# QKV products as single fp32 matmuls, two copies of the QKV weights by layer, and table loads written into ScalarE's list

## The chip, the cores and the metric

The kernel runs on the 8 cores of one Trainium2 chip. The time is device microseconds (us) of the slowest core. Three runs of the kernel before gave 960.24, 962.32 and 964.82 us; the median is 962.32 us. One more execution was taken with the hardware profiler; it took 963.0 us, and every row in this document is from its slowest core, core 5, whose span from first to last instruction is 961.2 us.

## What is computed

A gated recurrence (LSTM, 1024 steps, width 256) runs over each of two sequences. Its output goes through six layers, and the input is added at the end. In each layer:

```
h = shift_tokens(x)                       # half of the columns one token back
q, k, v = split(h @ Wqkv)                 # 256 -> 3 * 1024, 16 heads of 64
q, k = l2norm and scale, rotary
x = softmax(8 q k^T, windows of 64) v @ Wo + x
x = (a * gelu(gate)) @ W2 + b2 + x        # a, gate = split(layernorm(shift_tokens(x)) @ W1 + b1)
```

All inputs and outputs are fp32.

## The kernel before

Each core owns a stretch of one sequence and works on it alone. **The LSTM stage** (`lstm_stage`, from line 209) cuts the sequence into 32 segments that run side by side, so it needs 72 steps. TensorE (PE) multiplies, ScalarE (ACT) takes the tanhs and VectorE (DVE) combines them. Meanwhile SyncE (SP) loads weights and constants (`prefetch`, line 1602), each behind a step. **The layer stage** (`layer_stage`, from line 563) works on 24 tiles of 128 tokens (`TILES`), in the order layer by layer. 22 of them ask for attention (`asks`); two, the first tile of the second and of the fourth layer, only give keys and values to the tile behind them.

The work is an order written out by hand. `passes` (line 706) goes over the asking tiles in *slots*. In a slot, tile x does attention and feed-forward, tile y (the next one) its QKV products, norms and rotary, p (the one before x) the last matmuls of its feed-forward, and k, where there is one, is the tile that only gives keys and values. Each engine has its own list for a slot (`slot`: PE line 1059, ACT line 1244, DVE line 1469, POOL line 831, SP line 742) and goes through it strictly in order, with waits on semaphores between the engines. There are 21 slots with both x and y, a first one with y alone and two behind the last y.

**QKV.** The weights of a layer are six pieces c of 256 x 512. `qkv(y, c, k)` (line 883) adds, for one half k of the 256 rows, the product of the tile with piece c into a PSUM bank. The operands are split into two float32r parts, x = x_high + x_low and w = w_high + w_low, and three matmuls of 128x512 are issued:

```python
for n, (x_part, w_part) in enumerate(((x_high, wq_high), (x_high, wq_low), (x_low, wq_high))):
    ins = nc.tensor.matmul(mm[bank(y, c)][:, :], x_part[:, place, k, :], w_part[:, c, k, :], ...)
```

A full tile has 12 such products. PE's list of a slot is, in short: `scores(x, 0)`, `turn_qk(x, 3)`, `w2_rows(p)`, the eight products of k if there is one, the four products of pieces 0 and 1 of y, `turn_p(x, 0)`, `scores(x, 1)`, `turn_p(x, 1)`, then attention with products of pieces 2 and 3 between, `wo_first`, `wo_last`, `qkv(y, 4, 1)`, `turn_stream(x)`, `turn_qk(y, 0)`, `qkv(y, 5, 1)`, `qkv(y, 4, 0)`, `turn_qk(y, 1)`, `turn_back(x)`, `turn_qk(y, 2)`, `w1_gate`, `w1_val`, `qkv(y, 5, 0)`.

**The splits.** The tile is split by ACT (`high_part`, line 190) and POOL (`low_part`, line 193). The weights are split by ACT (`split_high`, line 1559) and DVE (`split_low`, line 1566) out of a stage of four pieces that SP fills (`Pieces.load`, line 1543). The first layer's pieces are split in quarters within LSTM steps 16 to 43. For every later layer six pieces are split around the end of the layer before (`split_w`, lines 1140 and 1322), where the old piece is no longer read. Each load waits for the split that frees its place in the stage.

No load is written in the source; each is placed right before the first activation that needs it: before `gelu(x, 0)` (line 1242) and before `exp(x, 0, 0)` (line 1196).

Of the kernel before, what the change touches and what calls it, by code (L numbers as in the profile page):

```python
# [6 lines left out]
F32R = mybir.dt.float32r  # L7
# [5 lines left out]
P = 128  # L13
# [16 lines left out]
STAGES = 4  # L30
# [43 lines left out]

SPLITS, QUARTERS = 16, 4
# [97 lines left out]
class Shared:  # L173

    def __init__(self, nc, sb, sem, xa, edge, consts_in, CONSTS):
        self.nc, self.xa, self.edge, self.consts_in, self.CONSTS = nc, xa, edge, consts_in, CONSTS
        self.xb = sb("xb", [P, KT * (SPAN + 2)])
        self.x_high, self.x_low = (sb(name, [P, 3, KT, TILE], F32R) for name in ("x_high", "x_low"))
# [5 lines left out]
        self.high_done, self.low_done = Count(sem("high_done"), lambda tile: (1,)), Count(sem("low_done"), lambda tile: (1,))  # L185
# [4 lines left out]
    def high_part(self, tile):  # L190
        return self.nc.scalar.activation(self.x_high[:, tile.i % 3, :, :], self.shifted(tile.c), ACT.Identity)

    def low_part(self, tile):
        return self.nc.gpsimd.tensor_tensor(self.x_low[:, tile.i % 3, :, :], self.shifted(tile.c), self.x_high[:, tile.i % 3, :, :], ALU.subtract)
# [14 lines left out]
def lstm_stage(nc, block, sb0, sem0, steps_in, Wx, Wh, small_in_dram, shared, prefetch, pieces_of_w):  # L209
# [5 lines left out]
    with ExitStack() as ctx:  # L215
# [40 lines left out]
        blanked, ended, again_edged, again_high, again_low = sem("blanked"), sem("ended"), sem("again_edged"), sem("again_high"), sem("again_low")  # L256
# [27 lines left out]
        def _(pool):  # L284
# [25 lines left out]
            shared.high_done.wait(pool, TILES[0], 1)  # L310
            shared.low_done.inc(shared.low_part(TILES[0]))
            pool.wait_ge(flag_set, 1)
            apart_ = pool.value_load(flag[0:1, 0:1], min_val=0, max_val=1)
            with pool.If(apart_ > 0):
                shared.low_done.wait(pool, TILES[0], 1)
# [7 lines left out]
                pool.wait_ge(again_high, 1)  # L323
                shared.low_part(TILES[0]).then_inc(again_low, 1)
                pool.wait_ge(again_low, 1)

        @block.tensor
        def _(pe):
# [53 lines left out]
            with where_apart(nc, pe, apart_, past):  # L382
# [10 lines left out]
                pe.wait_ge(again_low, 1)  # L393

        @block.scalar
        def _(act):
# [26 lines left out]
            shared.high_done.inc(shared.high_part(TILES[0]))  # L423
            act.wait_ge(flag_set, 1)
            apart_ = act.value_load(flag[0:1, 0:1], min_val=0, max_val=1)
            with act.If(apart_ > 0):
# [7 lines left out]
                shared.high_part(TILES[0]).then_inc(again_high, 1)  # L434
                act.wait_ge(again_high, 1)

        @block.vector
        def _(dve):
# [64 lines left out]
            for t in range(STEPS):  # L503
# [7 lines left out]
                if t - SPLITS - QUARTERS in range(PIECES * QUARTERS):  # L511
                    pieces_of_w.split_low(dve, *divmod(t - SPLITS - QUARTERS, QUARTERS))
# [50 lines left out]
def layer_stage(nc, block, sb0, sem0, shared, consts, weights, dram, out):  # L563
# [3 lines left out]
    with ExitStack() as ctx:  # L567
# [3 lines left out]
        def sem(name):  # L571
# [3 lines left out]
        xa, xb, edge, zeros, x_high, x_low, kT, power, u = (shared.xa, shared.xb, shared.edge, shared.zeros, shared.x_high, shared.x_low,  # L575
                                                            shared.kT, shared.power, shared.u)
        high_done, low_done = shared.high_done, shared.low_done
        pieces_of_w, wo_, w1_, w2_, wo_in, w1_in, w2_in = weights
        Wo, W1, W2 = dram
        wq_high, wq_low = pieces_of_w.high, pieces_of_w.low  # L580
# [143 lines left out]
        def renewed(tile, late):  # L724

            if tile is None or not tile.last or tile.final:
                return []
            early = range(3) if TILES[tile.i + 1].asks else range(PIECES)
            return [c for c in range(PIECES) if (c not in early) == late]  # L730

# [3 lines left out]

        def ahead_of(l):

            return l * PIECES + STAGES
# [25 lines left out]
        def _(pool):  # L764
            def split_x(tile):

                high_done.wait(pool, tile, 1)
                low_done.inc(shared.low_part(tile))
# [976 lines left out]
```

## Time and profile before

| | |
|---|---|
| median of three runs | 962.32 us (960.24 to 964.82) |
| the profiled execution | 963.0 us |
| its span on the slowest core | 961.2 us (cores: 956.2 to 961.2) |
| mean granted TensorE clock | 0.988 on core 5, 0.988 to 0.995 on all |
| busy: PE matmul, weight loads | 842.8 us (88%), 680.0 us (71%) |
| busy: ACT, DVE, POOL | 653.6 us (68%), 639.5 us (67%), 464.1 us (48%) |
| DMA | 14.5% of 16 engines, 46 GB/s from HBM |

The share of PE is that of its records, whose ends are modelled and overlap the next start; the distance from start to start tells what a matmul really takes. In the table of groups, a line is that of the instruction, "out<-in" are the program's names, and "idle before" is how long the engine stood still before it. A plain fp32 matmul is recorded as two records, a float32r matmul as one.

### The profile page before, as it was taken

The page shows a single profiled execution, that of the slowest core. Times are in us where ns is not written, and L with a number is a line of the kernel's source. Part 1 is how long each engine was busy: PE and PEld are TensorE (multiplying, and loading weights), DVE is VectorE, ACT ScalarE, POOL GpSimd, SP SyncE. Part 2 cuts the span into 40 slices and gives each one's busy share as a digit, 9 for nine tenths or more (in the row PEclk, how much of TensorE's full clock was granted, in tenths as well). Part 3 has the DMA queues.
Part 4 walks back from the last instruction along what each step waited for, and adds up shares of the span by engine and source line. Part 5 has one row for each costly group of instructions (what it writes and reads, how often), then busy time and mean ns, then how long its engine had stood idle before and what let it go on. Part 6 is the DMA issues. An engine that isn't in the chain of part 4 may idle for free.

```text
span 961.2 us, 27919 instructions; the slowest of 8 cores (956.2 to 961.2 us)
## 1 busy us (share of the span) xinstructions
PE 842.8 (88%) x11207; PEld 680.0 (71%) x11207; DVE 639.5 (67%) x1611; ACT 653.6 (68%) x1813; POOL 464.1 (48%) x592
## 2 busy tenths in 40 slices
PE   6677777778899999999998999989999999999987
PEld 3455555555778777878877888768787778777866
DVE  3556665555666778676678666796778677867761
ACT  1334433332797788779787977887788778877882
POOL 1000011114555768765575556676656665666530
PEclk8999999999899999999999999999999999999999
DMA  5230111200000004220013300032102410121000
GB/s 142 91 98 25 56 60 47 80 19 3 1 2 1 2 1 133 61 78 3 1 40 120 112 2 1 10 124 106 34 2 89 146 36 2 45 103 37 6 8 6
DMA packets 11430, 46.45 MB, mean 48 GB/s; under 512 B 1440, under 2 KB 2720, under 8 KB 10016
## 3 DMA queue, kind: packets, MB, share of 16 engines
q1 hardware_dynamic: 11152, 44.43, 14.5%
q8 instruction: 91, 1.49, 0.6%
q14 instruction: 43, 0.35, 0.1%
q10 hardware_dynamic: 144, 0.18, 0.1%
HBM read 44.21 MB, written 0.39 MB: 46 GB/s over the span
## 4 chain that ended last, share of the span: by engine, by line
PE 43%; ACT 33%; DVE 13%; issue 7%; POOL 2%; DMA 2%; DVEq 0%; SPq 0%; POOLq 0%; ACTq 0%
ACT pr L1196 15%; PE st L1008 8%; PE mm L897 5%; PE ports L334 5%; PE st L984 4%; PE st L975 4%; PE tt L910 3%; ACT pT L1130 3%; ACT raw L1130 3%; ACT L1196 2%; PE dd L960 2%; PE vv L1008 2%; ACT state L404 2%; ACT sq L1156 2%; ACT tcell L412 2%
## 5 line engine op out<-in xcount | busy, mean ns | idle before, releaser
L794 POOL TENSOR_TENSOR turned<-raw,rotl 128x256 f32<-128x256 f32 x176 | 134.5, 784 | 153.6 <-issue 98.5
L897 PE MATMUL mm<-wq_high,x_high 128*128 128x512 f32 x280 | 125.9, 450 | 7.3 <-issue 3.3
L1196 ACT ACTIVATE pr<-st,nb,qn 128x128 f32<-128x128 f32 x264 | 118.2, 497 | 0.4
L897 PE MATMUL mm<-wq_low,x_high 128*128 128x512 f32 x280 | 111.9, 400 | 0.0
L897 PE MATMUL mm<-wq_high,x_low 128*128 128x512 f32 x280 | 111.7, 399 | 0.0
L303 POOL TENSOR_SCALAR xa<-hT 128x20 f32<-128x20 f32 x64 | 16.7, 291 | 196.1 <-DVE hT L477 196.1
L334 PE MATMUL ports<-wh,hT 128*32 128x128 f32 x1136 | 48.5, 280 | 57.1 <-DVE hT L477 52.6
L404 ACT ACTIVATE state<-ports 128x128 f32<-128x128 f32 x72 | 20.0, 278 | 114.2 <-PE ports L334 102.8
L334 PEld LDWEIGHTS ports<-wh,hT 128*32 128x32 f32 x1136 | 30.1, 109 | 89.7 <-issue 88.0
L805 POOL TENSOR_TENSOR qn<-ss,power 128x8 f32<-128x8 f32 x44 | 87.0, 1976 | 3.7
L346 PE MATMUL of_x<-wx,xs 128*32 128x256 f32 x1152 | 81.2, 390 | 4.9 <-DVE wx L487 4.3
L1335 DVE TENSOR_TENSOR qk<-raw,rotl 128x512 f32<-128x512 f32 x92 | 75.0, 816 | 14.9 <-ACT raw L1130 14.3
L805 POOL TENSOR_TENSOR kn<-ss,power 128x8 f32<-128x8 f32 x48 | 82.2, 1713 | 4.0
L1008 PE MATMUL st<-xnT,w 128*128 128x128 f32 (+1 forms) x616 | 77.9, 278 | 2.0 <-ACT xnT L1130 0.9
L1008 PEld LDWEIGHTS st<-xnT,w 128*128 128x128 f32 x616 | 72.3, 192 | 7.3 <-ACT xnT L1130 5.1
L1130 ACT ACTIVATE qT<-tt 128x512 f32<-128x512 f32 x44 | 26.3, 598 | 73.6 <-PE tt L910 72.1
L943 PE MATMUL pt<-ident,pr 128*128 128x128 f32 x352 | 56.4, 283 | 13.7 <-ACT pT L1130 10.7
L897 PEld LDWEIGHTS mm<-wq_high,x_high 128*128 128x128 f32 x280 | 53.7, 192 | 18.3 <-issue 6.8
L1156 ACT ACTIVATE sq<-mm 128x512 f32<-128x512 f32 x92 | 58.8, 639 | 10.0 <-PE mm L897 10.0
L1054 PE MATMUL pt<-u,w 128*128 128x128 f32 (+1 forms) x528 | 63.6, 275 | 2.2 <-DVE u L1440 2.2
L943 PEld LDWEIGHTS pt<-ident,pr 128*128 128x128 f32 x352 | 38.3, 141 | 37.3 <-DVE pr L1401 32.4
L1354 DVE TENSOR_TENSOR qk<-qk,turned 128x512 f32<-128x512 f32 x92 | 64.1, 697 | 0.4
(148 smaller groups left out, 2311.0 us busy)
## 6 DMA issues: line engine op xcount, KB each, us to landing
wq_stage<-in_Wqkv SPq DMA_DIRECT2D x36, 512.0 KB, 4.0
w<-in_W SPq DMA_DIRECT2D x5, 1408.0 KB, 6.6
wo<-in_Wo SPq DMA_DIRECT2D x5, 1024.0 KB, 5.7
w<-in_W SPq DMA_DIRECT2D x5, 768.0 KB, 4.2
w<-in_W SPq DMA_DIRECT2D x2, 704.0 KB, 4.2
wx<-in_Wx SPq DMA_DIRECT2D x2, 512.0 KB, 7.5
wh<-in_Wh SPq DMA_DIRECT2D x2, 512.0 KB, 12.0
wo<-in_Wo SPq DMA_DIRECT2D x2, 512.0 KB, 4.4
```

The costliest lines, as they stand in the source:

```text
L334: ins = nc.tensor.matmul(bank[j * QUAD:(j + 1) * QUAD, 0:cols.stop - cols.start], left(k), w[:, k, j, cols], start=False, stop=(k == KT - ...
L346: ins = nc.tensor.matmul(of_x[n % 2][q * QUAD:(q + 1) * QUAD, 0:4 * HC], xs[:, k, j % SEG, j // SEG:j // SEG + SEGS], wx[:, k, q, :], star ...
L794: ins = nc.gpsimd.tensor_tensor(dst[:, :, a, :], src[:, :, 1 - a, :], tab[:, :, a, :].broadcast_to([P, 8, HALF]), ALU.mult)
L805: norm_in.inc(nc.gpsimd.tensor_tensor(qn[:, y.b, hs] if c % 2 == 0 else kn[:, hs], ss[:, y.r, c, :], power[:, 0:8], ALU.pow))
L897: ins = nc.tensor.matmul(mm[bank(y, c)][:, :], x_part[:, place, k, :], w_part[:, c, k, :], start=(k == 1 and n == 0), stop=(k == 0 and n = ...
L943: last_ins = nc.tensor.transpose(columns(pt, n), pr[:, q % 2, n * TILE:(n + 1) * TILE], ident[:, :])
L1008: last_ins = nc.tensor.matmul(columns(bank, at)[:, lo:], w1[:, k, tile * P:(tile + 1) * P], xnT[:, k, lo:], start=(starts and k == 0), sto ...
L1130: return nc.scalar.activation(dst, src, ACT.Identity, **kw)
L1156: nc.scalar.activation(sq[:, bank(y, c), :], mm[bank(y, c)][:, :], ACT.Square)
L1196: ins = nc.scalar.activation(pr[:, q % 2, n * TILE:(n + 1) * TILE], columns(st_of[q], n), ACT.Exp, bias=nb[:, at:at + 1], scale=qn[:, x.b, ...
L1335: mul_done.inc(nc.vector.tensor_tensor(heads(qk[:, c, :]), heads(raw[:, c, :]), tab.broadcast_to([P, 8, DHEAD]), ALU.mult))
L1354: ins = nc.vector.tensor_tensor(qk[:, c, :], qk[:, c, :], turned[:, bank(y, c), :], ALU.add)
```

## The change

One fp32 matmul takes the place of the three float32r ones. The tile is copied once by ACT (`take_own`), with no second half on POOL. The weights of two layers lie side by side (`wq[:, l % 2]`); SP loads the piece of layer l + 2 into the place of layer l's when the last tile of layer l has used it, and nothing is split. SP's prefetches in the LSTM move to other steps. Three kinds of table loads are written out: Tanh ahead of everything, Gelu between `take_turned(y, 0)` and `take_turned(y, 1)`, Exp behind `gelu(x, 5)` and ahead of `take_v(y, 5)`; the automatic ones are gone. The diff, cut:

```diff
-        self.x_high, self.x_low = (sb(name, [P, 3, KT, TILE], F32R) for name in ("x_high", "x_low"))
+        self.x_own = sb("x_own", [P, 3, KT, TILE])
...
+    def take_own(self, tile):
+        return self.nc.scalar.activation(self.x_own[:, tile.i % 3, :, :], self.shifted(tile.c), ACT.Identity)
...
@@ lstm_stage, gpsimd
-            shared.high_done.wait(pool, TILES[0], 1)
-            shared.low_done.inc(shared.low_part(TILES[0]))
...
@@ lstm_stage, scalar
+            nc.scalar.preload_act_table(ACT.Tanh)
...
                 tanhs(first, t)
-                if t - SPLITS in range(PIECES * QUARTERS):
-                    pieces_of_w.split_high(act, *divmod(t - SPLITS, QUARTERS))
...
@@ lstm_stage, vector
-                if t - SPLITS - QUARTERS in range(PIECES * QUARTERS):
-                    pieces_of_w.split_low(dve, *divmod(t - SPLITS - QUARTERS, QUARTERS))
...
@@ layer_stage, sync
-                if y is not None and y.last and not y.final:
-                    for n in range(ahead_of(y.l + 1), min(ahead_of(y.l + 2), DEPTH * PIECES)):
-                        pieces_of_w.load(sp, n)
+                if y is TILES[0]:
+                    for c in range(PIECES):
+                        pieces_of_w.load(sp, 1, c)
+                if y is not None and y.last and y.l + 2 < DEPTH:
+                    for c in range(PIECES):
+                        pe_mm.wait(sp, y, c + 1)
+                        pieces_of_w.load(sp, y.l + 2, c)
...
@@ gpsimd, end of slot
-                for tile in behind(y):
-                    split_x(tile)
...
@@ qkv
-                        low_done.wait(pe, y, 1)
+                        own_in.wait(pe, y, 1)
                     if y.first or y.first_asks:
-                        pe.wait_ge(pieces_of_w.low_done, y.l * PIECES + c + 1)
+                        pieces_of_w.wait(pe, y.l, c)
...
-                for n, (x_part, w_part) in enumerate(((x_high, wq_high), (x_high, wq_low), (x_low, wq_high))):
-                    ins = nc.tensor.matmul(mm[bank(y, c)][:, :], x_part[:, place, k, :], w_part[:, c, k, :], start=(k == 1 and n == 0), stop=(k == 0 and n == 2))
+                ins = nc.tensor.matmul(mm[bank(y, c)][:, :], x_own[:, place, k, :], wq[:, y.l % 2, c, k * PIECE:(k + 1) * PIECE], start=(k == 1), stop=(k == 0))
...
@@ scalar
+            @asking
+            def exp_table(y):
+                nc.scalar.preload_act_table(ACT.Exp)
+
+            @feeding
+            def gelu_table(x):
+                nc.scalar.preload_act_table(ACT.Gelu)
...
                 square(k, 3)
-                split_w(x, slice(0, 1), late=True)
...
                 take_turned(k, 3)
-                split_w(x, slice(1, None), late=True)
                 take_o(x, 1)
-                split_w(y, slice(0, 2))
                 take_turned(y, 0)
+                gelu_table(x)
                 take_turned(y, 1)
...
                 gelu(x, 5)
+                exp_table(y)
                 take_v(y, 5)
-                split_w(y, slice(2, None))
                 mask_seed(y, 2)
...
@@ vector: the five calls of split_w are gone
...
@@ class Pieces
+        self.wq = sb("wq", [P, 2, PIECES, KT * PIECE])
+        self.landed = [[sem(f"wq{half}_in{c}") for c in range(PIECES)] for half in range(2)]
...
+    def load(self, eng, l, c):
+        eng.dma_start(self.wq[:, l % 2, c, :], self.dram[l, :, c * KT * PIECE:(c + 1) * KT * PIECE]).then_inc(self.landed[l % 2][c], 16)
...
@@ prefetch: QKV pieces behind steps 2 to 12, constants 14 to 20, Wo, W1, W2 24 to 44
-            for n in range(STAGES, PIECES + STAGES):
-                after_step(18 + 4 * (n - STAGES))
-                pieces_of_w.load(sp, n)
...
-                after_step(45 + 8 * n)
+                after_step(24 + 8 * n)
```

## Rows read from the trace of the kernel before

**Rows 1.** the page's chain that ended last, shares of the span by engine
```profile
PE 43%; ACT 33%; DVE 13%; issue 7%; POOL 2%; DMA 2%; DVEq 0%; SPq 0%; POOLq 0%; ACTq 0%
```

**Rows 2.** timeline of ACT, a slot in the layers: start us, us, instruction, [idle before]
```profile
566.83 1.28 ACT L1196 ACT_TABLE_LOAD   x1
...
568.13 0.46 ACT L1196 ACTIVATE pr<-st,nb,qn 128x128 f32<-128x128 f32 x1
...
572.14 0.60 ACT L1130 ACTIVATE pT<-pt 128x512 f32<-128x512 f32 x1
...
588.45 0.60 ACT L1130 ACTIVATE kT<-tt 128x512 f32<-128x512 f32 x1 [1.23 <-PE tt L910]
...
588.99 0.81 ACT L1130 ACTIVATE xnT<-pt,vecs 128x128 f32<-128x128 f32 x2
...
595.68 0.36 ACT L1242 ACTIVATE u<-st,vecs 42x128 f32<-42x128 f32 x1
...
596.07 0.60 ACT L1130 ACTIVATE vb<-mm 128x512 f32<-128x512 f32 x1
...
597.53 0.60 ACT L1130 ACTIVATE kT<-tt 128x512 f32<-128x512 f32 x1 [0.21 <-PE tt L910]
...
598.14 1.28 ACT L1196 ACT_TABLE_LOAD   x1
```

**Rows 3.** timeline of PE, the same slot
```profile
566.02 2.79 PE L1054 MATMUL pt<-u,w 128*128 128x64 f32 x24
...
568.62 0.48 PE L897 MATMUL mm<-wq_high,x_high 128*128 128x512 f32 x1
...
571.50 0.60 PE L943 MATMUL pt<-ident,pr 128*128 128x128 f32 x4
...
585.74 0.41 PE L994 MATMUL st<-ident,xb 128*128 128x128 f32 x2 [0.22 <-DVE xb L1320]
...
589.85 2.94 PE L1008 MATMUL st<-xnT,w 128*128 128x128 f32 x24
...
594.08 1.06 PE L1008 MATMUL dd<-xnT,w 128*128 128x128 f32 x8
```

**Rows 4.** groups by line and form, PE: records | busy us, mean ns | idle before
```profile
L897 PE MATMUL mm<-wq_high,x_high 128*128 128x512 f32 x280 | 125.9, 450 | 7.3 <-issue 3.3 <-POOL x_low L194 1.5 <-DVE wq_low L1569 1.4
...
L346 PE MATMUL of_x<-wx,xs 128*32 128x256 f32 x1152 | 81.2, 390 | 4.9 <-DVE wx L487 4.3 <-issue 0.6
...
L1008 PE MATMUL st<-xnT,w 128*128 128x128 f32 x560 | 71.0, 278 | 1.7 <-ACT xnT L1130 0.9
```

**Rows 5.** timeline of PE, a step of the LSTM
```profile
195.67 1.07 PE L346 MATMUL of_x<-wx,xs 128*32 128x256 f32 x16
```

**Rows 6.** timeline of ACT, change from the second to the third layer
```profile
471.32 1.28 ACT L1196 ACT_TABLE_LOAD   x1
...
503.96 1.28 ACT L1196 ACT_TABLE_LOAD   x1
...
518.57 2.07 ACT L1562 ACTIVATE wq_high<-wq_stage 128x1024 fp32r<-128x1024 f32 x2
...
536.30 1.28 ACT L1196 ACT_TABLE_LOAD   x1
```

**Rows 7.** timeline of PE, change from the first to the second layer
```profile
365.14 0.48 PE L897 MATMUL mm<-wq_high,x_high 128*128 128x512 f32 x1
...
382.11 0.66 PE L943 MATMUL pt<-ident,pr 128*128 128x128 f32 x4
```

**Rows 8.** chain in order of time, first slot of the layers
```profile
223.54 4.57 PE mm L897 x12
...
228.99 3.59 PE mm L897 x15
```

**Rows 9.** timeline of ACT, a step of the LSTM with a quarter split
```profile
91.73 0.40 ACT L1562 ACTIVATE wq_high<-wq_stage 128x256 fp32r<-128x256 f32 x1
...
93.37 0.28 ACT L404 ACTIVATE state<-ports 128x128 f32<-128x128 f32 x1 [1.24 <-PE ports L334]
```

More of the change, by code:

```diff
@@ L29 @@
 PIECES, PIECE = 6, 512
-STAGES = 4
 HG = 4
@@ L184, in __init__ @@
         self.cleared, self.x0_in = sem("layers_cleared"), sem("x0_in")
-        self.high_done, self.low_done = Count(sem("high_done"), lambda tile: (1,)), Count(sem("low_done"), lambda tile: (1,))
+        self.own_in = Count(sem("own_in"), lambda tile: (1,))
     def shifted(self, c):
         return own_columns(self.xa)[:, :, c * TILE:(c + 1) * TILE]
[L190 to L194, printed above, removed]
+    def take_own(self, tile):
+        return self.nc.scalar.activation(self.x_own[:, tile.i % 3, :, :], self.shifted(tile.c), ACT.Identity)
     def clear_edges(self, signal):
@@ L255, in lstm_stage @@
         wx_in, wh_in = [sem(f"wx_in{k}") for k in range(KT)], [sem(f"wh_in{k}") for k in range(KT)]
[L256 removed]
+        blanked, ended, again_edged, again_own = sem("blanked"), sem("ended"), sem("again_edged"), sem("again_own")
         bias_ready, wx_ready, cleared, bits_set = sem("bias_ready"), sem("wx_ready"), sem("cleared"), sem("bits_set")
@@ L314, in _ @@
             with pool.If(apart_ > 0):
-                shared.low_done.wait(pool, TILES[0], 1)
+                shared.own_in.wait(pool, TILES[0], 1)
                 with pool.Fori(0, SEGS - 1):
@@ L722, in layer_stage @@
         U_ORDER = [2, 3, 4, 5, 0, 1]
[L724 to L730, printed above, removed]
         def bank(y, c):
             return y.pieces.index(c) % 2
-        def ahead_of(l):
-            return l * PIECES + STAGES
         @block.sync
@@ L764, in _ @@
         def _(pool):
-            def split_x(tile):
-                high_done.wait(pool, tile, 1)
-                low_done.inc(shared.low_part(tile))
             @present
@@ L1130, in copy, with take_own @@
                 return nc.scalar.activation(dst, src, ACT.Identity, **kw)
-            def split_x(tile):
+            def take_own(tile):
                 if tile.l:
@@ L1136, in split_x @@
                 pe_mm.wait(act, tile, PIECES, back=3)
-                low_done.wait(act, tile, 1, back=3)
-                high_done.inc(shared.high_part(tile))
-            def split_w(tile, places, late=False):
-                for c in renewed(tile, late)[places]:
-                    pe_mm.wait(act, tile, c + 1)
-                    pieces_of_w.split_high(act, (tile.l + 1) * PIECES + c)
+                own_in.inc(shared.take_own(tile))
             @present
@@ L1289, in slot @@
                 for tile in behind(y):
-                    split_x(tile)
+                    take_own(tile)
                 gelu(x, 0)
@@ L1320, in at_edge @@
                 done.inc(nc.vector.tensor_scalar(before_edge(buf, 1), before_edge(buf, 1), edge[:, 1:2], None, ALU.mult))
-            def split_w(tile, places, late=False):
-                for c in renewed(tile, late)[places]:
-                    pieces_of_w.split_low(dve, (tile.l + 1) * PIECES + c)
             @present
@@ L1536, in __init__, with wait @@
     def __init__(self, nc, sb, sem, Wqkv):
[L1537 to L1572 removed]
+        self.dram = Wqkv
+        self.wq = sb("wq", [P, 2, PIECES, KT * PIECE])
+        self.landed = [[sem(f"wq{half}_in{c}") for c in range(PIECES)] for half in range(2)]
+    def load(self, eng, l, c):
+        eng.dma_start(self.wq[:, l % 2, c, :], self.dram[l, :, c * KT * PIECE:(c + 1) * KT * PIECE]).then_inc(self.landed[l % 2][c], 16)
+    def wait(self, eng, l, c):
+        eng.wait_ge(self.landed[l % 2][c], (l // 2 + 1) * 16)
 def build_program(nc, steps_in, Wx, Wh, small, Wqkv, qk_scales, Wo, W1, W2, layer_vecs, rotary, window_masks, edges, own_x,
```

67 lines of the change are left out of this document (13 added, 54 removed).

## The prediction, as it was put on record

> **What bounds the kernel now.** First I read the chain that ended last [rows 1]: PE and ACT share three quarters of it, so neither is the bound alone, and what matters is which of them arrives last at each meeting point. Then I read one slot on both engines. From one Exp table load to the next is 598.14 - 566.83 = 31.31 us [rows 2]; the slots away from a change of layer all lie between 31.0 and 31.4. Two places decide it.
>
> *Place one* is `turn_p(x, 0)` and its copy `take_p(x, 0)`. PE has worked without a gap since the feed-forward: w1, one product, scores, a transpose, w2 from 566.02, four products from 568.62, and then `turn_p` at 571.50, which ends at 571.50 + 0.60 = 572.10 [rows 3]. ACT, coming from its own side (kT copy, table load, eight exps, a square), begins the copy at 572.14 [rows 2]. The two arrive together, within the 0.04 that a signal takes. ACT therefore has nothing to win there by being earlier, and PE has no slack: each nanosecond added to PE's list between w1 and `turn_p` is paid. From there to `wo_last` the slot runs on ACT and its answers.
>
> *Place two* is the start of w1. It begins at 589.85 [rows 3], right behind the xnT copies (588.99 + 0.81 = 589.80), and they stand in ACT's list behind the kT copy at 588.45, which waits for PE's transpose of y's piece 1 [rows 2]. That transpose comes behind the two products (5, 1) and (4, 0). So these are on the path too.
>
> **The price of one product.** Before: the first float32r record of a run starts early (0.48 long for the usual 0.40) and really streams from about 568.70; 12 records to 571.50 make 0.233 each, so 0.70 us a product [rows 3]. After: one plain fp32 matmul, recorded as two. No row has one of 512 columns. Rows that bound it: a plain record of 256 columns has a mean of 390 ns, about what a float32r record of 512 columns has (400 in its groups for wq_low and x_low, 450 with the early starts in the group shown), and one of 128 columns has 278 [rows 4]. So a plain record streams its columns at half the speed. In the LSTM 16 such records of 256 columns go through four column groups at a time, and the last starts (1.07 - 0.38) = 0.69 behind the first, three rounds of some 0.213 and a little [rows 5]. 512 columns are then at least 2 x 0.213 = 0.427 a record. The upper bound is four times the spacing of 128 columns, (1.06 - 0.28) / 7 = 0.112 [rows 3], so 0.447. I take 0.427 and the 0.005 by which 0.112 exceeds a quarter of it: 0.432 a record, 0.863 a product, between 0.853 and 0.894. **The one matmul is 0.163 us dearer than the three**, though PE issues two records in place of three.
>
> Weighed against the Trainium skill: "FP8 and Floating Point Precision", section on TensorE precision notes, says that true fp32 makes four passes through the array. By that, four passes against three would be 0.93 at the spacing of the float32r records; the trace agrees in the order and makes it a little less.
>
> **The slot.** On the path at place one: the product (5, 0) behind w1 and the four of pieces 0 and 1, 5 x 0.163 = 0.81. At place two: (5, 1) and (4, 0), 0.33. The product (4, 1) lies beside `add_attention`; PE waited 0.22 for DVE in this slot [rows 3], elsewhere it was close to a tie, so between 0 and 0.16, and I take 0.05. The five products of pieces 2 and 3 and their neighbours stand where PE waits for ACT's copies of the probabilities, and cost nothing while that cover lasts; four products grow by 0.65 there in all. Sum **+1.19 us a slot**.
>
> **The tables.** An Exp load takes 1.28, and from its start to the first exp is 568.13 - 566.83 = 1.30 [rows 2]. The chain names it on the path, but place one says that ending it earlier gives PE nothing. Also, ACT's list behind `gelu(x, 5)` is nearly full: from 596.07 it copies vb, a mask and kT with one wait of 0.21 [rows 2]. With the load written in at 596.05 the first exp comes at 599.2 in place of 599.4: the load has moved, not gone. Worth 0.2 a slot if ACT were the bound, nothing as PE is. The Gelu load goes into the 1.23 of waiting ahead of the kT copy at 588.45 [rows 2], which is now 0.33 longer and covers 1.30; without this cover it would cost up to 1.30 a slot. Where it was, it was hidden behind w1, so nothing is won. In the first slot an Exp load is new and lies beside scores. Tanh: same place, nothing.
> The Trainium skill, "ScalarE: Activation LUTs", section on what a table load costs, counts a drain of about 1.38 us with each load, 2.66 together. Here the row behind the load starts 1.30 after the load and the one ahead of it ended at once before, so the trace doesn't show the drain; by the page the written loads would have twice as much to hide.
>
> **The splits.** Change from the second to the third layer: 536.30 - 471.32 = 64.98 for two slots, against 2 x 31.31, so 2.36 more [rows 6]. It is the two weight splits ahead of `take_o(x, 1)` (2.07 [rows 6]) and two between `gelu(x, 5)` and the exps. They go. Three such changes: **-7.1**. DVE's splits and POOL's `low_part` go with them, all beside this. At the two changes where a tile k comes in, the splits wait for their own loads and hold PE up. There I count PE's list anew: in a usual slot, (5, 0) to `turn_p` is 571.50 - (594.97 - 31.31) = 7.84, of which five products are 3.50 and other work 4.34. With k it is 13 x 0.863 + 4.34 + 0.45 for one more transpose = 16.0 from 365.22, so 381.2, where 382.11 was [rows 7]: -0.9, and with +0.38 of the slot's other places -0.5. Two of them: **-1.0**.
>
> **The rest.** First slot: the chain is PE with 9 products in a row and some more behind (27 records [rows 8]), partly at the lower of the two clock levels; 11 or 12 x 0.163 = +2.0. LSTM: a quarter split of 0.40 is followed by 1.24 of idle time on ACT [rows 9], so taking it away gives nothing; DVE the same. SP: the pieces of layer l + 2 wait for the last tile's products, each in turn, and Wo stands behind them, but only for a point one slot later; the six of layer 1 go out at the first slot, with about 100 us to spare. More DMA early in the scan: 0 to 1 us either way, taken at nothing.
>
> **Sum.** 19 usual slots x 1.19 = +22.6; -7.1; -1.0; +2.0: +16.5 on the profiled execution's 963.0 us (span 961.2 and 1.8 around it) = 979.5. The median of the runs is 0.7 lower: **979 us**. With 0.853 or 0.894 a product and (4, 1) at either end a slot is 1.07 to 1.5: +14 to +22.
>
> **Rivals.**
> *The plain matmul is no dearer than 0.70* (slower becomes faster). The point is 0.35 us a record of 512 columns: under that PE is early at place one, ACT is the bound, and its 0.04 there and 0 to 0.2 a slot at the exps remain, with -7.1, and -2.0 for k's changes (its products at the old price): 963 - 9 - 2 = about 951. For it: no row of this width, and two records in place of three. Against: three rounds in the LSTM. Chance 0.08.
> *The table load was on the path after all*, 21 x 1.30 = 27 us off, of which ACT's full list gives back most; if half of it came, 979 - 14 = 965. For: the chain names it (ACT L1196). Against: the tie at place one. Chance 0.07, with a small part under the old time.
> *PE's additions partly covered*: if place two were bound by DVE's path to `turn_qk(y, 2)` instead, and w1 didn't move, 0.33 a slot less, 19 x 0.33 = 6 off: 973. Chance 0.15.
> *Dearer than counted*: the cover of pieces 2 and 3 breaks. PE waits 0.42 and 0.53 there and gets 0.65 more; if 0.3 a slot comes through, 6 more: 985. Chance 0.15.
> *It doesn't do what it says*: the loads written by hand add to automatic ones: 22 x 2.6 on ACT, +30 or more. Chance 0.01.
>
> **Numbers.** Forecast 0.54, rivals as above. A measurement of this kernel can tell about 0.5% from no change, some 5 us, so faster is under 957.5 and slower over 967. Faster: the first rival and part of the second, 0.11. Within: 0.09. Slower: 0.80. Range 966 to 986, which leaves out the first rival and the tails.
>
> **What would show it.** A record of the plain product should be some 0.60 long and 0.43 from its neighbour. Slots should be 32.4 to 32.6 us, also at changes of layer. `turn_p(x, 0)` should follow the products without a gap, and ACT should stand idle about 0.7 to 1 us before `take_p(x, 0)`, waiting for PE; before it waited for nothing. The Exp load should stand before vb, and the first exp right behind kT. If ACT has no idle time at `take_p(x, 0)`, or records are 0.35 apart, I'm wrong.

## The result, and the profile of the changed kernel

| | before | after |
|---|---|---|
| median of 4 runs each, alternating on one chip | 962.08 us | 976.54 us |
| ratio, 95% interval | | 1.0142 [1.0108, 1.0177] |
| profiled execution: slowest core, its span | core 5, 961.2 us | core 2, 973.1 us |
| spans of the cores | 956.2 to 961.2 us | 967.1 to 973.1 us |
| granted TensorE clock, mean | 0.988 to 0.995 | 0.989 to 0.995 |

One run of the changed kernel was disturbed, as was the profiled run of auto_tables below (granted clock 0.93 to 0.96 on four cores), and the ratios leave such runs out. The change made the kernel 1.4% slower, some 13.7 us. The forecast was 979.0 in a range of 966 to 986.

The same views, in the same order. First the page's chain that ended last, by engine, and two of its groups (busy time, mean ns of one, idle time ahead and its releaser):

```profile
PE 72%; ACT 12%; DVE 9%; issue 5%; DMA 1%; DVEq 0%; SPq 0%; POOLq 0%; POOL 0%; ACTq 0%
...
L865 PE MATMUL mm<-wq,x_own 128*128 128x512 f32 x560 | 270.1, 600 | 3.4 <-issue 3.3
...
L1098 ACT ACTIVATE pT<-pt 128x512 f32<-128x512 f32 x88 | 56.1, 637 | 26.3 <-PE pt L911 26.1
```

PE had 43% of the chain [rows 1] and has 72%; the tie between PE and ACT is broken. The product is L865 now: 560 records with a mean of 600 ns. ACT's copies of the probabilities, which stood behind 3.1 us of idle time in all of before, stand behind 26.3 us, and it is PE's transpose that ends it.

Now the timeline of PE in the slot that answers to [rows 3] (start us, us, engine, line, operation, idle time before):

```profile
575.58 2.79 PE L1022 MATMUL pt<-u,w 128*128 128x64 f32 x24
578.20 3.65 PE L865 MATMUL mm<-wq,x_own 128*128 128x512 f32 x8
581.69 0.60 PE L911 MATMUL pt<-ident,pr 128*128 128x128 f32 x4
...
595.93 0.41 PE L962 MATMUL st<-ident,xb 128*128 128x128 f32 x2
...
600.32 2.94 PE L976 MATMUL st<-xnT,w 128*128 128x128 f32 x24
...
604.55 1.06 PE L976 MATMUL dd<-xnT,w 128*128 128x128 f32 x8
...
607.92 2.84 PE L1022 MATMUL pt<-u,w 128*128 128x128 f32 x24
```

and of ACT, answering to [rows 2]:

```profile
574.05 1.28 ACT L1153 ACT_TABLE_LOAD   x1
575.34 0.60 ACT L1098 ACTIVATE vb<-mm 128x512 f32<-128x512 f32 x1
...
576.98 0.45 ACT L1165 ACTIVATE pr<-st,nb,qn 128x128 f32<-128x128 f32 x1
...
582.33 0.60 ACT L1098 ACTIVATE pT<-pt 128x512 f32<-128x512 f32 x1 [1.24 <-PE pt L911]
...
597.43 1.28 ACT L1157 ACT_TABLE_LOAD   x1
598.97 0.60 ACT L1098 ACTIVATE kT<-tt 128x512 f32<-128x512 f32 x1 [0.26 <-PE tt L878]
599.46 0.80 ACT L1098 ACTIVATE xnT<-pt,vecs 128x128 f32<-128x128 f32 x2
...
606.53 1.28 ACT L1153 ACT_TABLE_LOAD   x1
```

Four products from 578.20 to the transposes of the first probabilities at 581.69 take 3.49 us where they took 571.50 - 568.62 = 2.88 [rows 3]. Eight records that last 3.65 together are (3.65 - 0.60) / 7 = 0.436 apart, and in most slots 3.60, so 0.429: a product is 0.857 us, 0.157 more than three float32r matmuls. ACT reaches `take_p(x, 0)` early and waits 1.24 (1.10 in most slots, where 0.7 to 1 was forecast); before it came there by its own work [rows 2]. The first exp follows the kT copy at once, and the Gelu load stands ahead of the kT copy, which still waits 0.26 behind it, so the load is covered. Piece by piece against [rows 2, 3]:

| stretch | before | after | |
|---|---|---|---|
| first of the four products to `turn_p(x, 0)` | 2.88 | 3.49 | +0.61 |
| `turn_p(x, 0)` to `turn_stream` (L994, now L962) | 14.24 | 14.24 | 0 |
| `turn_stream` to the kT copy | 2.71 | 3.04 | +0.33 |
| kT copy to w1 | 1.40 | 1.35 | -0.05 |
| w1 to its last eight matmuls | 4.23 | 4.23 | 0 |

The one product behind w1 adds 0.16 more. That makes +1.05; a usual slot lasts 32.1 to 32.5 where it lasted 31.0 to 31.4. From one start of w1 to the next, by the median of the cores, 15 slots are 1.03 to 1.19 longer, the three at a usual change of layer 1.83 shorter and the two with a tile k 1.06 shorter.

### The profile page after: what moved, and what is told of

Read it like the earlier page. It is cut to its first block, busy times and chain, and to the rows that moved or that the text cites. A ratio compares the mean times of both kernels' runs of the same rounds, so it can differ in the third digit from the quotient of the medians.

```text
span 973.1 us, 27190 instructions; the slowest of 8 cores (967.1 to 973.1 us)
## 1 busy us (share of the span) xinstructions
PE 870.0 (89%) x10927; PEld 625.4 (64%) x10927; DVE 594.0 (61%) x1557; ACT 617.2 (63%) x1760; POOL 432.9 (44%) x568
## 4 chain that ended last, share of the span: by engine, by line
PE 72%; ACT 12%; DVE 9%; issue 5%; DMA 1%; DVEq 0%; SPq 0%; POOLq 0%; POOL 0%; ACTq 0%
PE mm L865 23%; PE st L976 8%; PE pt L1022 6%; PE ports L322 5%; PE tt L878 5%; PE dd L928 5%; PE st L943 4%; PE st L952 4%; PE pt L911 3%; ACT raw L1098 2%; PE st L895 2%; PE dd L976 2%; PE vv L976 2%; ACT state L392 2%; ACT tcell L400 2%
## 5 line engine op out<-in xcount | busy, mean ns | idle before, releaser
L865 PE MATMUL mm<-wq,x_own 128*128 128x512 f32 x560 | 270.1, 600 | 3.4 <-issue 3.3
L765 POOL TENSOR_TENSOR turned<-raw,rotl 128x256 f32<-128x256 f32 x176 | 134.7, 785 | 153.1 <-issue 105.0
L865 PEld LDWEIGHTS mm<-wq,x_own 128*128 128x128 f32 x560 | 95.0, 192 | 67.8 <-issue 65.7
L1098 ACT ACTIVATE qT<-tt 128x512 f32<-128x512 f32 x44 | 26.3, 597 | 84.8 <-PE tt L878 82.5
L1098 ACT ACTIVATE pT<-pt 128x512 f32<-128x512 f32 x88 | 56.1, 637 | 26.3 <-PE pt L911 26.1
L783 POOL COPY va<-vb 64x512 f32<-64x512 f32 x44 | 27.2, 619 | 98.3 <-ACT vb L1098 98.3
L1211 ACT ACTIVATE u<-st,vecs 128x128 f32<-128x128 f32 x132 | 41.3, 368 | 42.8 <-PE st L976 38.3
L878 PE MATMUL tt<-ident,qk 128*128 128x128 f32 x368 | 57.1, 278 | 12.5 <-ACT kT L1098 12.5
L1341 DVE TENSOR_REDUCE mx<-st 128x4 f32<-128x512 f32 x66 | 45.0, 682 | 35.0 <-PE st L895 33.1
```

Of the source, the lines that this page charges most:

```text
L765: ins = nc.gpsimd.tensor_tensor(dst[:, :, a, :], src[:, :, 1 - a, :], tab[:, :, a, :].broadcast_to([P, 8, HALF]), ALU.mult)
L865: ins = nc.tensor.matmul(mm[bank(y, c)][:, :], x_own[:, place, k, :], wq[:, y.l % 2, c, k * PIECE:(k + 1) * PIECE], start=(k == 1), stop=( ...
L878: last_ins = nc.tensor.transpose(columns(tt, j), qk[:, c, j * P:(j + 1) * P], ident[:, :])
L1098: return nc.scalar.activation(dst, src, ACT.Identity, **kw)
```

## The experiments

There are twelve kernels, in groups of four, four, three and one; those of a group ran on one chip, beside the kernel before. All ratios are to the kernel before, with their 95% interval; 0.001 is 0.96 us. In the expectations, chunk 0 or 1 is one of the two halves k of the 256 rows. "Scan" is the time from the first to the last tanh of the cell state in the LSTM, "layers" that from the first to the last QKV product, both as a mean of the eight cores of the profiled execution. They are 199.0 and 698.0 us before, 201.1 and 708.8 after.

**product_only: the product alone.** The kernel before, both splits and the automatic tables kept:

```diff
-for n, (x_part, w_part) in enumerate(((x_high, wq_high), (x_high, wq_low), (x_low, wq_high))):
-    ins = matmul(mm, x_part, w_part, start=(k == 1 and n == 0), stop=(k == 0 and n == 2))
+ins = matmul(mm, x_high, wq_high, start=(k == 1), stop=(k == 0))
```
(with x_high and wq_high as plain fp32, so full copies of x and W).

> The kernel before with one plain fp32 matmul per product; both splits stay, the low halves are computed and not read. My theory (PE pays each product on the path): 16 usual slots at 1.04 us, three slots at changes of layer where ScalarE is late anyway at 0.3, about 2 at each change with a tile k, 0.8 in the first slot: plus 22, so 984 us (982 to 986). Rival (the additions are covered, and the cost of the change lies elsewhere): 962 to 970.

Measured: 981.8 us, 1.0209 [1.0186, 1.0231], so +20.1 us, just under the expected range; scan 198.2, layers 718.4. Usual slots are 32.1 to 32.5, so 1.03 longer, but the three at a usual change of layer grow by 0.33 only and the two with a tile k by 0.65, where 2 was expected. All of the loss, and more, is the product.

**no_splits: the splits of weights alone.** Every later layer computes with layer 0's weights, so that nothing has to be split behind the first layer. The loads stay, but each now waits for a split of the first layer and for the load before it in its place.

```diff
 def split_w(tile, places, late=False):
-    for c in renewed(tile, late)[places]:
-        ...
+    pass
```

> The kernel before with its three float32r matmuls, but no weights are split behind the first layer: every later layer computes with the first layer's QKV weights, while the loads into the stage go on. My theory: the three changes of layer lose their 2.36 us each, 7.1, and the two with a tile k about 2.5 each: 950 us (947 to 953), and the slots at a change of layer are as long as the others. Rival (what stretches them is the loads or the next layer's wait for its input): 958 to 962.

Measured: 0.9885 [0.9861, 0.9909], -11.1 us, within the expected range; layers 683.9, 14.1 less, and scan 200.1, 1.1 more (why, stands under held_loads). The four slots over the change from the second to the third layer take 123.9 in place of 126.8: the splits cost 2.9 there, more than the 2.36 expected, and 2.8 at each of the two changes where a tile k comes in (median of the cores; 2.1 and 2.8 on the slowest).

**auto_tables: the changed kernel without the written loads.**

```diff
-nc.scalar.preload_act_table(ACT.Tanh)
...
-gelu_table(x)
...
-exp_table(y)
```

> The kernel after with the three written table loads taken out, so that the automatic ones come back. My theory: ScalarE stands idle 1.1 us at the copy of the first probabilities in each slot, so an Exp load behind the kT copy (first exp 0.2 later) costs nothing, nor does the Gelu load beside w1: 975.5 to 977.5 us. Rival (the written loads save what they cost): 1003 us, or 990 if half.

Measured: 974.5 to 975.7 us, 1.0139 [1.0115, 1.0163], the changed kernel's own 1.0142. In the changed kernel the written tables do nothing measurable. With product_only this divides the change into steps: the product +20.1, then taking both splits out, with the new places of the loads, -6.7 (1.0209 to 1.0139; the intervals make it -3.5 to -9.9), then the tables 0.

**tables_only: the written loads alone, on the kernel before.**

```diff
+exp_table(y)      # ACT, ahead of take_v(y, 5)
...
+gelu_table(x)     # ACT, behind take_turned(y, 0)
```

> The kernel before with the three written table loads and nothing else of the change. My theory: PE and ScalarE meet at the copy of the first probabilities within 0.04 us, so a ScalarE that is earlier waits there for PE: 960.5 to 962.5 us, no difference that can be told, the first exp about 0.2 us earlier in its slot, and about 0.2 us of new idle time on ScalarE before that copy. Rival (the Exp load was on the path): 21 times 1.3 less, 935 us, or some 949 if half of it comes.

Measured: 1.0083 [1.0057, 1.0109], 970.5 us: 8 us slower, where no difference was expected. Usual slots hold at 31.1 to 31.4, and in them ACT waits 0.32 to 0.44 at `take_p(x, 0)` where it waited for nothing, so the tie is as the prediction had it, and the Exp load was not on the path. The loss is at the changes of layer, where one slot is 35.4 to 36.6 for 33.9, and at the two with a tile k, 0.6 and 0.9 longer (medians of the cores). Its timelines, ACT, then DVE and PE:

```profile
501.82 1.28 ACT L1193 ACT_TABLE_LOAD   x1
...
505.22 1.04 ACT L1573 ACTIVATE wq_high<-wq_stage 128x1024 fp32r<-128x1024 f32 x1
...
508.15 0.46 ACT L1205 ACTIVATE pr<-st,nb,qn 128x128 f32<-128x128 f32 x1 [1.41 <-DVE nb L1398]
```
```profile
504.83 1.97 DVE L1580 TENSOR_TENSOR wq_low<-wq_stage,wq_high 128x1024 fp32r<-128x1024 f32 x1 [1.26 <-ACT wq_high L1573]
```
```profile
507.38 1.16 PE L1055 MATMUL pt<-u,w 128*128 128x128 f32 x8 [2.34 <-DVE u L1451]
```

The written load stands ahead of ACT's splits. In before the automatic one, at 503.96 [rows 6], stood behind them; this is the second of these splits there:

```profile
502.42 1.04 ACT L1562 ACTIVATE wq_high<-wq_stage 128x1024 fp32r<-128x1024 f32 x1
```

DVE's second low part in tables_only waits 1.26 for its high part, the feed-forward's last products `mult(x, 0)` and `mult(x, 1)` stand behind it in DVE's list, and W2's matmuls wait 2.34 for those. ACT in turn waits 1.41 for a bias from DVE. The load cost nothing by itself; it moved what was behind it. In the changed kernel there are no splits to move, and so it is free there.

**after_again, held_loads, swapped, moved_splits** went together on one chip, the first as the yardstick of the next two.

> The changed kernel once more, as the yardstick of the three beside it. Nothing is altered, so both theories expect 975.5 to 977.5 us and a ratio of 1.014 to the kernel before, with record starts 0.429 us apart inside a product, slots of 32.1 to 32.4 us, and a scan (first to last write of the cell state) near 201 us in the mean of the cores.

Measured: 1.0156 [1.0137, 1.0175], by runs of 975.8 to 977.5 us. Scan 200.2, layers 708.8.

**held_loads: when layer 1's weights are loaded.**

```diff
 if y is TILES[0]:
     for c in range(PIECES):
+        pe_mm.wait(sp, y, c + 1)
         pieces_of_w.load(sp, 1, c)
```

> The changed kernel, but SyncE waits ahead of each of its six loads of layer 1's weights until the product that last read that place has been issued in the first slot, so that the 3 MB no longer go out in one burst at 143 us, in the midst of the scan. Theory (the scan is longer because TensorE's issue stalls while the burst is under way: 1.73 us ahead of one matmul at 149.64 and 2.07 ahead of two at 156.73 in the profile of the changed kernel, steps of 4.04, 4.41 and 3.35 us in place of 2.71): the stalls are gone, the scan goes back from 201.1 to about 199 us in the mean of the cores and from 203.4 to about 200 on the slowest one, and the whole takes 2 to 3 us less than the changed kernel, 973.5 (972 to 975). The layer's second slot still finds its weights, since they have about a slot of 30 us to land. Rival (the stalls come from something else in the scan, as the loads have landed by 230 us in either kernel): steps over 3.3 us stay in the same places and the time stays at 976.5 (975.5 to 977.5). Third case (the held loads now come late for layer 1's first products): one slot longer by some us, over 978.

Measured: 972.68 us, 1.0117 [1.0102, 1.0132]: 3.8 us under after_again, 2.4 under the changed kernel's first measurement. Layers 709.0, unchanged; scan 198.6, 1.6 less in the mean, and on the slowest core its longest step behind the first two is 3.23 us. So the loads' burst costs, as the theory had it. SyncE's loads of these weights in before, after and held_loads, from their timelines:

```profile
85.01 56.09 SPq L1548 DMA_DIRECT2D wq_stage<-in_Wqkv  x6
```
```profile
143.51 5.14 SPq L1499 DMA_DIRECT2D wq<-in_Wqkv  x6
```
```profile
226.43 15.08 SPq L1500 DMA_DIRECT2D wq<-in_Wqkv  x6
```

In before, each load of the second layer waits for a split of the first, so six are spread over 56 us. After, nothing holds them, and the loads of 3 MB are issued within 5 us. TensorE in the changed kernel shortly behind:

```profile
149.64 0.38 PE L334 MATMUL of_x<-wx,xs 128*32 128x256 f32 x1 [1.73 <-issue]
...
156.73 0.41 PE L334 MATMUL of_x<-wx,xs 128*32 128x256 f32 x2 [2.07 <-issue]
```

and in after_again a single one, which makes one step 6.78 us in place of 2.71:

```profile
155.34 0.64 PE L334 MATMUL of_x<-wx,xs 128*32 128x256 f32 x2 [3.38 <-issue]
```

The windows of the two kernels (us, busy of PE, PEld, DVE, ACT, POOL, clock, DMA share, GB/s), after_again, then held_loads:

```profile
150.00:160.00 10.00, 6.06 (x149) 4.76 (x153) 3.38 (x16) 1.91 (x8) 1.43 (x6) 0.83 0.62 205
```
```profile
150.00:160.00 10.00, 6.98 (x247) 5.23 (x248) 5.37 (x26) 3.20 (x15) 1.96 (x8) 1.00 0.02 4
```

The granted clock is lower in the window with the stall too, 0.83 against 1.00, so a part of the lost time can be the clock's; the two are not separated.

The other kernels bear it out. In the nine whose loads are spread or held, the mean scan is 198.2 to 199.0; in the four with a burst (auto_tables aside) it is 200.1 to 201.1. In no_splits the same six loads go out at 197.67, not at 143.5, and the long stall has moved with them:

```profile
209.36 1.08 PE L346 MATMUL of_x<-wx,xs 128*32 128x256 f32 x8 [2.40 <-issue]
```

On the slowest cores of before and held_loads no wait of PE for issue in the scan is over 0.71 us; on their other cores the longest are 1.73 and 1.08, while each of the eight cores of after_again has one of 1.73 to 3.38 between 150 and 156. (One of 2.9 to 4.0 at the start of the layers stands in all kernels looked at.) That the stall comes and moves with the burst is shown.

What stops the issue is not shown by an experiment, but the DMA packets in the traces point to it. Each core also fetches its instructions by DMA, in packets of 16 KB (kind "instruction", queue q8). In the scan they start some 5.4 us apart, two steps, in which PE and its weight loads have 257 records. On the slowest core of after_again none starts between 144.5 and 153.1; the next ends at 153.98, and PE goes on at 155.34. The four kernels with a burst have 30 waits for issue over 1.5 us in the scan, on all cores together, and 29 of them end 1.3 to 1.6 us behind the end of such a packet (the other 0.8). So PE most likely waits for its own instructions, whose fetch comes late beside the loads.

**swapped: what stands ahead of the second turn of Q and K.**

```diff
 qkv(y, 5, 1)
-qkv(y, 4, 0)
 keep_busy(filling(y), 8)
 turn_qk(y, 1)
+qkv(y, 4, 0)
```

> The changed kernel with one line moved in VectorE's and TensorE's common order of the slot: the product of piece 4 of chunk 0 stands behind the second turn of Q and K in place of ahead of it. Theory (the tail of a slot is bound by TensorE's turn of K, ScalarE's two copies and the first W1 matmul, and what stands ahead of that turn on TensorE is on the path): ScalarE's copy of K comes 0.23 to 0.3 us earlier, then held by the Gelu table load ahead of it, W1's first matmul by as much, 19 slots by 0.25, so 971.5 us (970 to 973.5). Rival (W1's first matmul waits for the normed input of the next chunk, which VectorE has ready no earlier): the copy of K moves and W1 doesn't, and the time stays at 976.5 (975.5 to 977.5).

Measured: 971.38 us, 1.0100 [1.0085, 1.0115], so 5.4 us under after_again and 4.0 under the changed kernel's first measurement; layers 705.1, 3.7 under after_again, and a usual slot 0.16 to 0.18 shorter. Two stretches of its timelines, PE, then ACT:

```profile
465.75 0.41 PE L962 MATMUL st<-ident,xb 128*128 128x128 f32 x2
...
469.98 2.94 PE L976 MATMUL st<-xnT,w 128*128 128x128 f32 x24
```
```profile
467.25 1.28 ACT L1157 ACT_TABLE_LOAD   x1
468.54 0.60 ACT L1098 ACTIVATE kT<-tt 128x512 f32<-128x512 f32 x1
```

From `turn_stream` the kT copy comes after 2.79 (3.04 in the changed kernel) and w1 after 4.23 (4.39). So place two is PE's. Now the kT copy starts at the load's end with no wait: the written Gelu load has become what it waits for, the point at which the load stops being free.

**moved_splits: the splits left in, at other places.** The kernel before, with ACT's high parts in its idle stretch behind `take_o(x, 1)`, two of them on GpSimd, and DVE's low parts spread:

```diff
-early = range(3) if TILES[tile.i + 1].asks else range(PIECES)
+early = range(4) if TILES[tile.i + 1].asks else range(PIECES)
...
 take_o(x, 1)                            # ACT
-split_w(y, slice(0, 2))
+split_w(y, slice(0, 4))
...
 table(y)                                # POOL
+for c in renewed(x, True):
+    ...
+    pieces_of_w.copy_high(pool, (x.l + 1) * PIECES + c)
```

> The kernel before, with its three fp32 products by parts and its tables as they were, and only the places of the splits moved: ScalarE copies the high parts of pieces 0 to 3 in its idle stretch behind the output of the second half, GpSimd those of pieces 4 and 5, and VectorE subtracts the low parts where it has idle time instead of all in the last quarter of the slot. Theory (the 7.1 us that the changed kernel won at the changes of layer are the place of the splits and not their work, and the same can be had without the plain product): the two slots around a change of layer lose their 2.36 us of excess, three times, and those around the longer changes some 0.5 each, so 954 us (952 to 957), a ratio near 0.991. Rival (the splits find no free place: GpSimd copies a 128x512 piece slowly and shares VectorE's port, or a low part now holds back a rotation): the excess moves into the next slot and the time stays at 960 to 963.

Measured: 966.09 us, 1.0042 [1.0029, 1.0055]: slower than before, worse than either case. Taken from Exp load to Exp load, the first slot at a change falls to 31.05, the second rises to 33.76 (64.8 together, 65.0 before), and those with a tile k grow to 41.3 and 42.4 from 38.5 and 38.8. Lines of the second slot, DVE, POOL and ACT:

```profile
504.06 1.66 DVE L1394 SCALAR_TENSOR_TENSOR nb<-mx,qn 128x4 f32<-128x4 f32 x1
...
521.10 2.35 DVE L1580 TENSOR_TENSOR wq_low<-wq_stage,wq_high 128x1024 fp32r<-128x1024 f32 x2
```
```profile
504.66 2.19 POOL L1575 CAST wq_high<-wq_stage 128x1024 fp32r<-128x1024 f32 x2
```
```profile
505.75 0.46 ACT L1200 ACTIVATE pr<-st,nb,qn 128x128 f32<-128x128 f32 x1 [1.23 <-DVE nb L1394]
```

A bias of 128x4 elements on DVE takes 1.66 us. It starts beside a GpSimd multiplication and ends at 505.71, as the first of GpSimd's two copies does (505.69); all three usual changes look like this. A slot later, without the copies, it is 0.17 in the same kernel:

```profile
536.70 0.17 DVE L1394 SCALAR_TENSOR_TENSOR nb<-mx,qn 128x4 f32<-128x4 f32 x1
```

ACT's first exp waits 1.23 for it. It need not be a copy: in before, where GpSimd has none, the bias of a slot with a tile k is as slow beside GpSimd's multiplications. DVE, then POOL:

```profile
636.64 1.55 DVE L1387 SCALAR_TENSOR_TENSOR nb<-mx,qn 128x4 f32<-128x4 f32 x1
```
```profile
636.04 2.12 POOL L794 TENSOR_TENSOR turned<-raw,rotl 128x256 f32<-128x256 f32 x3
```

The Trainium skill's "GPSIMD Engine Reference", section on specifications, says that GpSimd's access to SBUF is shared with VectorE and contends with VectorE's instructions that have two SBUF inputs; the bias has two, and the 1.66 and 1.55 agree.

**before_swapped, moved_splits2, moved_swapped** test what is left of this.

```diff
 take_o(x, 1)                            # ACT
+split_w(x, slice(0, None), late=True)
+split_w(y, slice(0, cut(y, 4, 2)))
...
 rot_sum(k, 3)                           # DVE
+held_w(x)
 add_ffn(p, 0)
...
 fin_scale(y, 1)                         # DVE
+split_w(x, slice(0, 1), late=True)
 add_attention(x, 0)
 add_attention(x, 1)
+split_w(x, slice(1, 2), late=True)
```
(moved_splits2; `cut` leaves the changes with a tile k as they were, `held_w` is piece 3's low part, and the old places of these are empty; GpSimd copies nothing. before_swapped is the swap above on the kernel before, moved_swapped is both.)

> The kernel before with the same one line moved that gave the changed kernel 0.16 us a slot: the product of piece 4 of chunk 0 stands behind the second turn of Q and K. The tables are automatic here, so no load stands ahead of ScalarE's copy of K. Theory (TensorE's work ahead of that turn is on the path of the kernel before as well): K's copy comes 0.3 us earlier and W1's first matmul 0.15 to 0.3 us, over 19 slots 3 to 5 us, so 958 us (956.5 to 959.5), ratio 0.996. Rival (in the kernel before the copy of K is bound by VectorE's path through the normalisation, as the products there are shorter by 0.16 us): 961.5 to 962.5.

Measured: 960.88 us, 0.9991 [0.9960, 1.0023], no difference, which was the rival; slots as before. ACT and PE around place two:

```profile
585.36 0.60 ACT L1130 ACTIVATE kT<-tt 128x512 f32<-128x512 f32 x1 [0.81 <-PE tt L910]
586.33 0.81 ACT L1130 ACTIVATE xnT<-pt,vecs 128x128 f32<-128x128 f32 x2 [0.36 <-PE pt L1003]
```
```profile
586.46 0.66 PE L910 MATMUL tt<-ident,qk 128*128 128x128 f32 x4 [0.17 <-DVE qk L1354]
587.19 2.94 PE L1008 MATMUL st<-xnT,w 128*128 128x128 f32 x24
```

The kT copy comes 2.28 behind `turn_stream` (583.08) where it was 2.71, but xnT now waits for PE's turn of x, which stands behind the moved product, and w1 comes 4.11 behind, as it did (4.11). In before three things arrive together at place two; in the changed kernel PE's products are the last alone.

> The kernel before with the splits placed anew, GpSimd taking none of them and the longer changes of layer left as they were: ScalarE copies pieces 0 to 3 in its idle stretch behind the output of the second half and pieces 4 and 5 in the same stretch of the next slot; VectorE's low part of piece 3 stands where it waits for W2, that of piece 4 behind the scaling of K and that of piece 5 behind the attention is added. Theory (in the first attempt GpSimd's two copies made VectorE's bias of the row maxima take 1.66 us in place of 0.17, piece 3's low part held back the second exponential, and two low parts ahead of the scaling cost some 1 us more): the slot behind the change falls from 33.8 to 31.3 to 32 us, the one of the longer changes goes back to 38.8, so 956.5 us (954.5 to 958.5). Rival (VectorE is bound there, and any low part put between the scaling and the statistics moves the slot by its own length): 33 us and more for that slot, 960 to 962.

Measured: 956.98 us, 0.9942 [0.9911, 0.9974]: faster than both kernels. The pair of slots at a change is 31.07 + 32.25 = 63.3, 1.7 under before, those with a tile k are 38.7, as long as before, layers 693.4, 4.6 under before. What remains of the excess is PE waiting 0.53 for piece 4's low part.

> Both edits together on the kernel before: the splits placed anew and the product of piece 4 of chunk 0 behind the second turn. If they are independent, their gains add: 956.5 less 4, so 953 us (951 to 956), ratio 0.991. If the low part of piece 5 is then the last thing that the products ahead of W1 wait for, the swap gains nothing in the slots behind a change of layer, 0.5 us less in all. Rival: one of the two gives nothing by itself, 957 to 959.

Measured: 956.07 us, 0.9939 [0.9900, 0.9978]: the same as moved_splits2, as before_swapped would have it, and not the sum expected.

**held_swapped: both edits on the changed kernel.**

> The changed kernel with both of the edits that helped it: the loads of layer 1's weights held back until the first slot, and the product of piece 4 of chunk 0 behind the second turn. One acts in the scan and the other in the slots, so if the two readings are right the gains add: 3.8 us and 5.1 us by the ratios of those runs, 3.1 of the second borne out by the slots (0.17 by 19), so 968.5 us (966.5 to 970), ratio 1.007: a change at its best that is still slower than the kernel before, by the part of its 1.04 us a slot that stands ahead of the turn of the first probabilities. Rival (the scan of the second run was only longer by chance and the loads have no part in it): 971 to 972.

Measured: 970.05 us, at the upper end of the range, and 1.0062 [1.0048, 1.0075], where 1.007 was expected; scan 198.8 as in held_loads, layers 704.7 as in swapped. The two gains add. With its loads and one product better placed the plain fp32 kernel is still slower than the kernel before.

## Why the prediction came out as it did

The verdict, slower, and 979.0 against 976.5 hold: the sum was 16.5, and 13.7 was measured. The mechanism, PE paying each product at the two places, holds too. But the sum is near in part by luck. From the first start of w1 to the last, over 20 slots with both x and y, its terms make 18 x 1.19 - 8.1 = 13.3, and the mean of the cores grows by 8.2 (683.0 to 691.2); the scan, taken at nothing, grows by 2.1.

- **The price of a product**, 0.863: measured 0.857 (0.429 a record). The bounds from 256 and 128 columns held it. By the rule of four passes that the prediction quoted from the Trainium skill's "FP8 and Floating Point Precision" it would be 0.93; the measurement decides for less.
- **The slot**, +1.19: measured +1.05 in the timelines above and 1.03 in most slots. Place one is +0.77 (0.81 predicted). Place two is +0.28 in this slot (0.33). (4, 1) is 0 (0.05): `turn_p` to `turn_stream` is 14.24 in both, so the cover of pieces 2 and 3 held too. Over the run product_only gives +20.1 where the prediction's additions were 22.6 + 2.0, also because the five slots at changes of layer grow by 0.33 and 0.65 only while the splits are there. Place two is PE's in the changed kernel (swapped), so the rival in which it moves by nothing fell.
- **The splits of weights**, -7.1 and -1.0: too small. By themselves they cost 2.86 us at each of the three usual changes and 2.8 at the other two (no_splits, medians of the cores). The excess over 2 x 31.31 misses that two usual slots there take 31.05 each. In the changed kernel the slot at a usual change is 1.03 - 2.86 = -1.83 against before, where 1.19 - 2.36 = -1.17 was forecast, and one with a tile k -1.06, where -0.5 was. Taken out behind product_only the splits give 9.6 in the layers (718.4 to 708.8), but the scan loses 2.9 in the same step (198.2 to 201.1, the burst), and -6.7 of the time is left.
- **The tables**, nothing: right for the changed kernel (auto_tables). The reason given was half of it. They are free only because the splits are gone; the same three instructions alone cost 8 us (tables_only), which the prediction didn't see: it asked what the load itself waits for, and not which instructions of ACT the load is moved ahead of and who waits for those.
- **The first slot**, +2.0 beyond the slot's own: from the first product to the first w1 the mean of the cores goes from 41.5 to 43.9, +2.4 with everything in it, where 2.0 and the slot's own additions were forecast. The seven kernels with float32r products have 40.7 to 42.3 there, the six with plain ones 43.0 to 44.2 (auto_tables aside). A single core tells less. In the profiled core of before that stretch was 42.95 at a granted clock of 0.65 in six of its microseconds:

```profile
244.00:250.00 6.00, 6.00 (x28) 4.83 (x29) 3.80 (x9) 4.90 (x19) 1.30 (x2) 0.65 0.00 0
```
and that of after 43.72, where it was 1.00:
```profile
247.00:253.00 6.00, 5.55 (x33) 2.91 (x30) 3.09 (x7) 5.99 (x21) 1.93 (x3) 1.00 0.01 3
```
So a single core against a single core shows +0.8. Float32r records are 0.43 apart in those microseconds of before in place of 0.23, the lower of the two clock levels. Which core is slow there changes from one profiled execution to the next (42.3 to 45.3 between the cores of after_again), so the lower clock is not put down to either kernel.
- **SyncE and the scan**, taken at nothing with "0 to 1 us either way": this step failed. It is 2.1 us in the mean of the scan (1.2 in after_again), and holding the loads back is worth 2.4 to 3.8 us of the time. The prediction had the loads at the first slot; but nothing ties them to it, as SyncE's list runs ahead of the other engines, and they go out at 143.51.

Together: 20.1 - 6.7 + 0 = 13.4, against 13.7 measured; the scan's loss is inside the -6.7, as product_only doesn't have the burst and auto_tables does.

## What to carry to other kernels

Float32r by high and low parts was worth its splits here: per 128x512 block it is 0.70 us against 0.857 for one plain fp32 matmul, and about half of what the splits cost was their place in two lists (moved_splits2 got back 5.6 us, 2.5 to 8.6 by its interval, of the 11.1 that no_splits shows), so ask first where such work stands before it is thrown out. When an instruction is written into a list, cost what it is moved ahead of, and not only itself; and when a wait is deleted from a queue, look for what the wait was holding back, here 3 MB of loads that then run in the midst of a latency-bound loop. Where three arrivals tie at a meeting point, moving one of them forward gives nothing until a change has made it the last alone.

## What the runs showed of the hardware that was not expected

- TensorE waits for issue for 1.7 to 3.4 us on every core of after_again while 3 MB in six loads are on the way (205 GB/s over ten microseconds), in a loop that does not use that data. With the loads spread over 56 us or held back, the longest such wait on the slowest core is 0.71 (on one other core of before 1.73). 29 of 30 waits over 1.5 us end 1.3 to 1.6 us behind the end of a DMA packet that brings instructions.
- A VectorE operation of 4 columns with two SBUF inputs takes 0.17 us, and up to 1.66 beside GpSimd: beside a copy of 128x1024 and a multiplication in moved_splits, and 1.55 beside multiplications alone in the kernel before.
- Plain fp32 records of 512 columns are 0.429 us apart, two to a matmul; float32r ones 0.233.
